# Loading and scaling the attention input x1 in more, smaller pieces in a one-core routed-FFN / attention / routed-FFN kernel

### Which function is being tuned?

```python
x = x + 0.5 * ffn(layernorm(x), macro_w, micro_w, gate_w, up_w, down_w)   # this is x1
x = x + attention(layernorm(x), Wq, bq, Wk, bk, Wv, bv, Wo, bo, attn_scale)
x = x + 0.5 * ffn(layernorm(x), macro_w, micro_w, gate_w, up_w, down_w)

# attention: q, k, v = x @ W.T + b, 16 heads of 8; masked scores; softmax; @ v; @ Wo.T + bo
# ffn: a sigmoid router takes one of 4 groups, both experts of it are weighed;
#      out = sum_e w_e * (silu(x @ gate_e) * (x @ up_e)) @ down_e
```

### What was edited?

The load of 48 tiles becomes six loads of 8 tiles. The first is issued behind the negated maxima of batch 0 instead of ahead of them, the other five at the end of SP's iterations 0 to 4, behind the negated maxima sent there. Their scaling, one set of 48 tiles at the end of DVE's iteration 1, becomes a set of 16 at the end of iteration 2 and a set of 32 at the end of iteration 6. ACT's wait for the scales follows the new sets.

```diff
-X1_CHUNKS = (0, 2, 8, 16, NT)
-SCALED = 16
+X1_CHUNKS = (0, 2, 8, 16, 24, 32, 40, 48, 56, NT)
+SCALED = (8, 16, 32, NT)
+X1_HEAD = 3
...
-        x1_in = [sem(f"x1_in{i}") for i in range(4)]
+        x1_in = [sem(f"x1_in{i}") for i in range(9)]
...
-                for c in range(3):
+                for c in range(X1_HEAD):
                     load_x1(c)
...
                 write_parts(1, 1)
-                load_x1(3)
                 send_negmax(0, 0, 0)
+                load_x1(X1_HEAD)
...
                             send_negmax(n + 1, 0, 1 - r)
+                    if known(b) and X1_HEAD + 1 + b < 9:
+                        load_x1(X1_HEAD + 1 + b)
...
             def norm_ahead(n, k):
-                act.wait_ge(ln1_scales, 1 if 4 * n + k < SCALED else 2)
+                act.wait_ge(ln1_scales, 1 + sum(4 * n + k >= end for end in SCALED[1:3]) if known(n) else 3)
...
-                scale_rows(8, SCALED)
+                scale_rows(SCALED[0], SCALED[1])
...
-                    if b == 1:
+                    if known(b) and b == 2:
                         dve.wait_ge(x1_in[3], 16)
-                        scale_rows(SCALED, NT)
+                        dve.wait_ge(x1_in[4], 16)
+                        scale_rows(SCALED[1], SCALED[2])
+                    if known(b) and b == 6:
+                        for c in range(5, 9):
+                            dve.wait_ge(x1_in[c], 16)
+                        scale_rows(SCALED[2], SCALED[3])
```

### Where does the old version spend its time?

How to read it: one execution, slowest core, us unless ns; L and a number is a source line. 1 busy time by engine, 2 the same in 40 slices (tenths; PEclk the granted TensorE clock), 3 DMA queues, 4 the chain that set the end, 5 groups by cost and what they waited for, 6 DMA issues and landing times.

```text
span 1058.3 us, 25999 instructions
## 1 busy us (share of the span) xinstructions
PE 890.3 (84%) x8305; PEld 706.4 (67%) x8305; DVE 776.0 (73%) x3693; ACT 660.8 (62%) x1434; POOL 588.6 (56%) x723
## 2 busy tenths in 40 slices
PE   7736999999866888898888888888887289999995
PEld 6725999989624565566556556655654169999995
DVE  5495777777575888888888788888884857666663
ACT  5535777767214676776776677677666167777662
POOL 4105777777243465665555566555533047777773
PEclk9999999999986899999999999999999589999998
DMA  9071331111257433444333344444310431111110
GB/s 290 2 163 32 89 87 51 49 48 46 58 168 192 103 90 96 110 115 114 106 101 95 97 106 121 109 107 106 105 37 2 105 85 47 48 49 48 49 46 21
DMA packets 79981, 92.41 MB, mean 87 GB/s; under 512 B 9604, under 2 KB 70732, under 8 KB 74856
## 3 DMA queue, kind: packets, MB, share of 16 engines
q1 hardware_dynamic: 70888, 73.62, 26.3%
q0 software_dynamic: 8960, 17.14, 5.8%
HBM read 59.15 MB, written 30.48 MB: 85 GB/s over the span
## 4 chain that ended last, share of the span: by engine, by line
PE 35%; DVE 23%; issue 12%; DMA 10%; ACT 9%; POOL 8%; SPq 1%; POOLq 0%; ACTq 0%; DVEq 0%
DVE bank L1245 10%; PE bank L1491 5%; POOL prob L611 5%; ACT prob L913 4%; DMA q_stack<-negmaxT 4%; PE bank L1528 3%; DMA prob<-token_rows,ids 3%; PE bank L1459 3%; PE bank L1590 3%; PE bank L1460 3%; PE bank L1461 3%; DVE maxs L1245 3%; PE bank L1404 2%; PE bank L1574 2%; PE bank L1533 2%
## 5 line engine op out<-in xcount | busy, mean ns | idle before, releaser
L1245 DVE CUSTOM_DVE_ANT_0 bank<-bank,mask_qk 128x256 f32<-128x256 f32 (+1 forms) x1024 | 331.2, 390 | 82.3 <-PE bank L1553 78.2
L662 POOL TENSOR_SCALAR_AFFINE_SELECT prob<-prob 128x512 f32<-128x512 f32 x256 | 159.1, 637 | 197.3 <-ACT prob L913 197.0
L913 ACT ACTIVATE prob<-bank 128x512 f32<-128x512 f32 x384 | 219.5, 606 | 47.2 <-PE bank L1569 32.1
L611 POOL DMA_INDIRECT prob<-token_rows,ids x140 | 144.5, 1032 | 113.0 <-DVE ids L1149 70.7
L1194 DVE TENSOR_TENSOR ffn_space<-ffn_space,bank 128x512 f32<-128x512 f32 x140 | 96.1, 686 | 84.3 <-ACT ffn_space L788 66.4
L1491 PE MATMUL bank<-down_s,ffn_space 128*128 x1120 | 151.1, 278 | 5.2 <-DVE ffn_space L1194 4.4
L1491 PEld LDWEIGHTS bank<-down_s,ffn_space 128*128 128x128 f32 x1120 | 136.9, 192 | 11.0 <-issue 10.5
L1245 DVE DVE_READ_ACCUMULATOR2_ANT maxs<- 128x1 f32 x1024 | 144.0, 141 | 0.0
L1569 PE MATMUL bank<-q_stack,k_stack 98*128 98x256 bf16 x512 | 99.0, 275 | 19.0 <-DMA q_stack<-negmaxT 18.6
L766 ACT ACTIVATE pv_s<-prob 128x128 f32<-128x128 f32 x140 | 67.7, 492 | 74.9 <-DMA prob<-token_rows,ids 74.8
L1553 PE MATMUL bank<-k_stack,q_stack 96*128 96x256 bf16 x512 | 95.5, 279 | 3.8 <-DVE maxs L1245 2.8
(11 more groups left out here) (194 smaller groups left out, 2010.3 us busy)
## 6 DMA issues: line engine op xcount, KB each, us to landing
q_stack<-qk_parts SPq DMA_DIRECT2D x32, 576.0 KB
k_stack<-qk_parts SPq DMA_DIRECT2D x96, 192.0 KB
qk_parts<-ffn_space SPq DMA_DIRECT2D x64, 192.0 KB, 2.3
token_rows<-rows SPq DMA_DIRECT2D x16, 528.0 KB, 7.9
rows<-in_x SPq DMA_DIRECT2D x8, 512.0 KB, 7.1
rows<-x SPq DMA_DIRECT2D x1, 3120.0 KB, 15.1
prob<-token_rows,ids POOLq DMA_INDIRECT x140, 2.6
x<-norm_space,ids POOLq DMA_INDIRECT x70, 2.3
```

Of the source, the lines that this page charges most:

```text
L611: g.indirect_dma_start(slot_rows[:, u, :], None, row_dram[r][:, :], bass.IndirectOffsetOnAxis(ap=ids[:, s:s + 1], axis=0), bounds_check=TO ...
L662: g.affine_select(out=some, in_=some, compare_op=ALU.is_ge, fill=0.0, base=0, pattern=[[0, 4], [1, P]], channel_multiplier=-1).then_inc(pr ...
L913: s_.activation(dst, src[:, :], ACT.Exp).then_inc(st_free, 1)
L1245: ins = v_.tensor_tensor_reduce(src[:, j * keys:(j + 1) * keys], src[:, j * keys:(j + 1) * keys], mask_qk[:, 0:keys], 1.0, LEAST, ALU.add, ...
```

### How long did it take before?

| | |
|---|---|
| time, median of 3 runs | 1063.76 us (1061.23 to 1064.7) |
| profiled execution | 1060.07 us, span 1058.3 us |
| mean granted TensorE clock | 0.963 |
| PE busy | 890.3 us (84%) |
| DVE busy | 776.0 us (73%) |
| ACT busy | 660.8 us (62%) |
| POOL busy | 588.6 us (56%) |
| load of 48 tiles | 3120 KB, 15.1 us to landing |

### What was expected?

At the head of the attention stage everything waits for one small transfer, batch 0's negated maxima behind the 48-tile load. 1063.8 - 7.8 + 1.5 + 0.5 gives about 1058, with a little of the clock 1057.5 us; range 1053 to 1062.

### Did it help?

The edit hardly moved the run time (+0.31%).

The changed kernel takes 1066.87 us (median of 20 runs) against 1062.76 us (20 runs): ratio 1.0031, interval 1.0017 to 1.0045. It is slower, if only by some 3 us. Where a difference in us stands beside a ratio it is worked out from the ratio; that of the medians can be about 1 us off it. The profiled execution took 1066.76 us.

What follows compares the result with a forecast made beforehand.

Steps and rivals of the forecast that it cites:

- 0.5 us for the small loads: Later stacks and parts: small loads stand ahead by a sixth of the big one's bytes each; slack hides most, 0.5 us.
- The first landing: Head of the attention stage: batch 0's negated maxima land by about 320.5, first exp moves 330.19 to 322.4, 7.8 us sooner.
- That the gain passes to the end: Attention stage: the 7.8 us lies on the path to the end, the stage behind being a chain from batch to batch.
- The cost of one more scaling set: DVE, making maxima PE waits for: sets of 16 and 32 cost 2.5 and 3 us; about 2.3 added, 1.5 summed.
- The clock: PE's clock may return a little earlier as PE no longer stands idle; nothing counted for it.
- The other side: Pair-1 stacks late behind a load, five later loads delaying about 1.5 us each, extra scaling: about 1065 us; slower 0.04.

### Why was the prediction wrong?

The prediction said 1057.5 us, faster: 7.8 us less at the head of the attention stage, 1.5 us more for one scaling set, 0.5 us for the small loads. The measured time is 1066.87 us, 0.31% slower. (The time of before that it started from, 1063.8 us of three runs, lies 1.0 us above the median of 20.) Two terms of that sum failed, the 0.5 us for the small loads and the 1.5 us for the scaling. The loss has two causes of like size. A piece of x1 stands ahead of the stack reads and with them delays the next negated maxima, which costs 0.6 to 0.8% (6 to 8 us). The scaling sets stand where GpSimd works on SBUF and stretches them, which costs 0.4 to 0.6% (4 to 6 us). With both mended by place and the same work done, the kernel takes 0.84% less than before (1054.23 against 1062.87 us), about 9 us, which is more than the 6 us forecast.

**The first landing: right.** The negated maxima of batch 0 had waited behind the load of 48 tiles, and PE with them for 9.23 us. After the change PE's first scores come at 321.60 instead of 329.55 us, and the first exp, counted from the first copy of negated maxima, 7.7 us sooner: 7.8 was forecast. The copy of the next batch's negated maxima follows that of the first after 16.1 instead of 25.3 us, and after 17.2 in five other profiled executions that start as early: a gain of 8 to 9 us.

**That the gain passes to the end, with 0.5 us for the small loads: wrong.** The forecast treated the stage behind as a chain that simply starts earlier, with slack to hide the loads' delays. The slack had been made by the very wait that was removed. Between the negated maxima of batches 0 and 1 the same queue carries the stack reads of pair 1, 2.36 MB in 15 to 19 us, and a small transfer issued behind them waits for them. Before, they ended at 342.8 us and the negated maxima of batch 1 were issued at 342.9. After, the maxima were issued at 335.1 and the reads, with a piece of x1 ahead of them, still ended at 342.8: PE idled 5.9 us and then ran with the clock granted at 0.50, the 1.2 GHz level, in the ten microseconds from 340. That execution was the worst of three: in two kernels that differ only in the later scaling sets, so not up to this point, PE waited 3.3 and 4.4 us. With the pieces regrouped so that none stands ahead of stack reads, the wait was 0.3 us (two executions), the negated maxima of batch 2 came 30.1 us after the first instead of 33.5 to 36.5, and the kernel was 0.59% faster than the changed one. With the whole 48-tile load merely moved behind the first negated maxima, and so ahead of the stack reads, the kernel was 0.20% slower than before: the reads then end at 351.8 us, and the early start is worth nothing.

The Trainium skill states the order that bears on this, in "DMA: Bandwidth & Descriptors", section "Queues, rings and completion order": on each DMA engine descriptors are consumed in ring order. By that rule an 8 KB transfer issued behind 2.36 MB waits until its engines have taken up what was issued ahead of it. The trace agrees: 8.5 us from issue to landing against a median of 2.2.

**The cost of one more scaling set: the right thing, mis-sized.** The forecast took sets of 16 and 32 tiles at 2.5 and 3 us from the set of 48 (3.2 us) and counted 1.5 us net. With the scaling split and nothing else changed the kernel was 0.77% slower than before, 8.2 us, more than five times that. The sets had also been moved from the end of an odd iteration of DVE to the ends of even ones. There GpSimd splits queries and keys, DVE's small SBUF-to-SBUF operations last until GpSimd's end, and a set takes 5.4 us; the maxima behind it come late, PE waits, and its clock falls (0.56 in ten microseconds behind the set, there). The intervals with a set were 18.2 and 18.3 us instead of 13.1 and 13.8. With the changed kernel's sets at the ends of iterations 1 and 5 the same operations took 3.2 us, the two intervals 13.3 and 13.1, and the kernel was 0.40% faster than the changed one. There the two sets lengthened their own intervals by 1.4 and 1.1 us, together no more than the 2.7 us of the one set before: the added set costs next to nothing by itself, and its place costs the rest. The forecast had the duration of the set and did not ask what the other engines do at the new place.

The four combinations, as ratios to the kernel before, show how the loss splits:

```
                              sets at iterations 2 and 6   at 1 and 5
a piece ahead of stack reads  1.0031 (the change)          0.9991
no piece ahead of them        0.9972                       0.9916
```

Against the kernel with both in a good place, the pieces' place alone costs 0.76% (8 us), the sets' place alone 0.56% (6 us), and both together 1.16% (12 us). Each of these is uncertain by about 0.2%, so the runs do not say which is the larger. Mending either alone already brings the time to that of before or below. The two also meet in one interval, from the negated maxima of batch 3 to those of batch 4 (16.6 us in the changed kernel). With the sets made nearly free it stayed at 16.1, held by a wait of 2.7 us for negated maxima. With the pieces regrouped it stayed at 17.3, held by the set. With the sets moved it fell to 13.3, the loads untouched, as the longer interval ahead gave the stack reads time to end.

On the mechanism of the stretched operations the Trainium skill has, in "SBUF — State Buffer", section "SBUF: two separate sides", that the port pair VectorE and GpSimd share is an exclusive lock: a VectorE operation with two SBUF inputs and a GpSimd operation that reads SBUF block each other for the whole instruction. The trace agrees: the last operation of the set of 16, which reads two tiles, took 1.02 us and ended at 375.84, GpSimd's at 375.80; with the sets moved it took 0.18 us. That it is this port and nothing else that both engines share was not tested apart.

**The clock: the forecast counted nothing, and it went both ways.** It rose sooner at the start (0.86 instead of 0.50 from 320 to 330 us) and was at 0.50 from 340 to 350, where it had been 1.00. Around the wait for batch 1 it cost little on balance: the negated maxima of batch 2 came 6.4, 3.3 and 5.2 us later than with the pieces regrouped, in three executions that waited 5.9, 3.3 and 4.4 us. How much of the 4.5 to 5 us that a split set costs is low clock was not taken apart.

**The other side.** The forecast's strongest way to a slower result was stacks arriving late behind a load, more such delays from the later loads, and the extra scaling, about 1065 us. The queue was the right place to look, but PE waited for the negated maxima behind the stacks and hardly for the stacks themselves (0.8 us from 320 to 350 us), and the scaling was the small part of that sum where it was 4 to 6 us of the real one. That its 1065 lies near the measured 1066.9 is in part luck. Giving it a chance of 0.04 was the error of judgement: it judged slack by a stretch in which the start had still been 8 us later.

### What carries over to other kernels?

When a wait is removed, look for what had become ready during it: the next transfers of the same queue, up to the next small one that an engine waits for, set how much of the gain stays. Place bulk pieces in the stretch whose queue is emptiest until the next urgent transfer; regrouping the same six pieces so made the kernel 0.59% faster. An operation moved to another point of a loop has to be priced there, beside what the other engines do at that point: with the same two sets one iteration earlier the kernel was 0.40% faster. And read a small wait from more than one execution: the one that cost 5.9 us here cost 3.3 and 4.4 in two others.

### What did the runs show of the hardware?

- The issuer itself is held when much is queued. The two sends of 8 KB behind the 3.19 MB load kept SP's queue for 7.09 us, against 1.1 to 2.1 us for nearly all other such pairs, and with the load moved the next issue (a stack read) took 10.09 us instead of 0.8. The issues behind it in program order started only after it.
- Transfers of one queue differ nearly twofold in rate: the 48 tiles in 6,144 packets of 520 bytes passed in 12.0 us (265 GB/s), the stack reads of pair 1, 288 packets of 8,192 bytes, in 15.2 us at best (155 GB/s). The larger load was the quicker one. What sets the rate was not tested apart.
- Small DVE operations on SBUF were stretched beside GpSimd's at both places of the sets: from 0.17 us to 0.49 to 1.10 us, each ending 0.02 to 0.04 us after a GpSimd operation. A set of 16 tiles took 5.4 us beside GpSimd's splits and 3.2 us away from them.
